# A graph layer on one core: node groups finished inside the edge loop, narrower count products, and a reordered first step

## The edit

- Groups 0 to 10 of the 13 groups of four tiles are finished inside the loop, each in the second step after the one behind which no edge reaches its nodes (`FINISHED_IN`). A new check on the data guards that. Groups 11 and 12 are finished at the end.
- The own term now comes from three bf16 products of the parts with a negated identity (`turn`); all three parts of `W` are accumulated in one bank of PSUM (`finish_tile`), and VectorE then does the bias, the relu and the addition of `x` (`finish`).
- `x` is loaded again into `h` in steps 1 to 4, and finished groups are stored in the loop.
- `apply` runs on 137 and 95 columns rather than 140 and 98; the slack falls from 15 to 12.
- The edge rows of the first three blocks are requested ahead of the table's last large store.
- The first step takes its three counted blocks first, and spreads its 15 counts over 15 slots rather than 28.

```diff
-NC = {15: 140, 10: 98}
-SLACK = 15
+NC = {15: 137, 10: 95}
+SLACK = 12
+FIRST_ORDER = (0, 1, 2, 3, 4, 5)
+FIRST_EDGES = 3
+FIRST_COUNTS_TO = COUNTED[0] * J
-COUNTS = [[min(n * k // COUNTS_TO, n) for k in range(SPS * J + 1)] for n in TILES]
+COUNTS = [[min(n * k // (COUNTS_TO if i > 0 else FIRST_COUNTS_TO), n) for k in range(SPS * J + 1)] for i, n in enumerate(TILES)]
+STEP_NODES = SPS * SUB * N // E
+LAST_STEP = [-(-(t1 * P + EARLY_NODES) // STEP_NODES) - 1 for t0, t1 in GROUPS]
+FINISHED_IN = [i + 2 for i in LAST_STEP if i + 2 < STEPS]
+LATE = len(FINISHED_IN)
...
@@ sync
             for c in range(NCH):
                 sp.wait_ge(parts_ready, c + 1)
+                if c == NCH - 1:
+                    sp.wait_ge(ids_t, 6)
+                    for n in range(FIRST_EDGES):
+                        load_edges(n)
...
+                    if n % SPS == 3:
+                        i = n // SPS
+                        if 1 <= i <= len(XCH):
+                            load_x(i - 1)
+                        if i - 2 in FINISHED_IN:
+                            store(FINISHED_IN.index(i - 2))
@@ scalar
-                        if c == TILES[i] // 2 and i % 2 == 0:
-                            copy_turned(i // 2)
+                        if c == TURNED_AT and i in FINISHED_IN:
+                            copy_turned(FINISHED_IN.index(i))
+                for g in range(LATE, len(GROUPS)):
+                    copy_turned(g)
@@ vector
+            def finish(g):
+                t0, t1 = GROUPS[g]
+                rows = in_use(t1 - 1)
+                s = acc[0:rows, 0, t0 * P:t1 * P].rearrange("p (t f) -> p t f", f=F)
+                dve.wait_ge(group_done, g + 1)
+                dve.tensor_tensor(s, sum_bank(g)[0:rows, 0:(t1 - t0) * F].rearrange("p (t f) -> p t f", f=F),
+                                  b_all[0:rows, :].unsqueeze(1).to_broadcast([rows, t1 - t0, F]), ALU.add).then_inc(group_read, 1)
+                dve.wait_ge(group_read, g + 1)
+                c = max(c for c in range(len(XCH)) if XCH[c][0] <= t0)
+                dve.wait_ge(x_back[c], 32 if XCH[c][1] == NT else 16)
+                hg = h[0:rows, t0:t1, :]
+                dve.scalar_tensor_tensor(out=hg, in0=s, scalar=0.0, in1=hg, op0=ALU.max, op1=ALU.add).then_inc(out_ready, 1)
...
-                    if i % 2 == 1:
-                        own_term(i // 2)
+                        if p == 1 and i - 1 in FINISHED_IN:
+                            finish(FINISHED_IN.index(i - 1))
@@ tensor
+            def turn(g):
+                t0, t1 = GROUPS[g]
+                if g < LATE:
+                    pe.wait_ge(group_read, g)
+                for k in range(t1 - t0):
+                    for m in range(PARTS):
+                        last = pe.matmul(turn_bank(g)[:, k * P:(k + 1) * P], parts[:, t0 + k, m, :], minus_eye[:, :],
+                                         start=m == 0, stop=m == PARTS - 1)
+                last.then_inc(turned, 1)
+            def finish_tile(g, k):
+                t0, t1 = GROUPS[g]
+                if k == 0:
+                    pe.wait_ge(turn_copied, g + 1)
+                if k < t1 - t0:
+                    t, rows = t0 + k, in_use(t0 + k)
+                    o = sum_bank(g)[0:rows, k * F:(k + 1) * F]
+                    pe.matmul(o, staged_tiles(g)[:, k, 0:rows], wt[:, 0, :], start=True, stop=False)
+                    pe.matmul(o, acc[:, 0, t * P:t * P + rows], wt[:, 2, :], start=False, stop=False)
+                    last = pe.matmul(o, acc[:, 1, t * P:t * P + rows], wt[:, 1, :], start=False, stop=True)
+                    if k == t1 - t0 - 1:
+                        last.then_inc(group_done, 1)
...
-                        if p == 1 and i % 2 == 0:
-                            turn_rows(i // 2)
-                        if p == 1 and i % 2 == 1:
-                            own_product(i // 2)
+                        if i in FINISHED_IN:
+                            g = FINISHED_IN.index(i)
+                            if p == 0:
+                                pe.wait_ge(apply_added, LAST_STEP[g] + 1)
+                                pe.wait_ge(subs_added, SPS * (LAST_STEP[g] + 1))
+                                turn(g)
+                            if p >= SPS - FB:
+                                finish_tile(g, p - (SPS - FB))
                 open_apply(STEPS - 1)
+                for g in range(LATE, len(GROUPS)):
+                    turn(g)
                 apply(STEPS - 1, 0, NT * PARTS)
...
-            pe.wait_ge(sums_ready, 1)
-            for g, (t0, t1) in enumerate(groups):
...
-                    pe.matmul(o, acc[:, 0, t * P:t * P + rows], wt[:, 2, :], start=True, stop=False)
-                    last = pe.matmul(o, acc[:, 1, t * P:t * P + rows], wt[:, 1, :], start=False, stop=True)
+                pe.wait_ge(sums_ready, 1)
+                for g in range(LATE, len(GROUPS)):
+                    for t in range(FB):
+                        finish_tile(g, t)
```

More of the change, by code:

```diff
@@ L63 @@
 GATHERS = GATHER0[STEPS]
-TURNS = 13
 assert SUBS * SUB == TAIL0
@@ L72 @@
 PARTS = 3
-NC = {15: 140, 10: 98}
-SLACK = 15
+NC = {15: 137, 10: 95}
+SLACK = 12
 CLEAR = {n: v - 2 * SLACK for n, v in NC.items()}
-CB = max(NC.values())
+CB = 127 + CW
+assert CB >= max(NC.values())
 CLEARED_AT = 4
@@ L87 @@
 CHOTS = 5
-TURN = 4
-assert TURN * TURNS >= NT
+EARLY_NODES = 80
+TURNED_AT = 2
 APPLY_FROM, APPLY_TO = 2, (SPS - 1) * J
 COUNTS_TO = SPS * J - 2
+FIRST_COUNTS_TO = COUNTED[0] * J
 LOAD_AT = 2
 APPLY = [min(max(NT * PARTS * (k - APPLY_FROM) // (APPLY_TO - APPLY_FROM), 0), NT * PARTS) for k in range(SPS * J + 1)]
-COUNTS = [[min(n * k // COUNTS_TO, n) for k in range(SPS * J + 1)] for n in TILES]
+COUNTS = [[min(n * k // (COUNTS_TO if i > 0 else FIRST_COUNTS_TO), n) for k in range(SPS * J + 1)] for i, n in enumerate(TILES)]
 GW = 448
@@ L105 @@
 FB = 4
[L106 to L110, removed]
+GROUPS = [(t, min(t + FB, NT)) for t in range(0, NT, FB)]
+STEP_NODES = SPS * SUB * N // E
+LAST_STEP = [-(-(t1 * P + EARLY_NODES) // STEP_NODES) - 1 for t0, t1 in GROUPS]
+FINISHED_IN = [i + 2 for i in LAST_STEP if i + 2 < STEPS]
+LATE = len(FINISHED_IN)
+assert len(set(FINISHED_IN)) == LATE and LATE == len(GROUPS) - 2 and SPS * SUB * N % E == 0
+XCH = ((0, 12), (12, 24), (24, 36), (36, NT))
 def gnn_program(nc, x, src, dst, edge, W, b, out):
@@ L129, in gnn_program @@
         parts = sb("parts", [P, NT, PARTS, F], BF16)
-        staged = sb("staged", [P, TURN, F], FP32)
+        staged = sb("staged", [P, FB + 1, F], FP32)
+        minus_eye = sb("minus_eye", [P, P], BF16)
         counts_flat = sb("counts", [P, 2 * HI * CB], BF16)
@@ L144, in gnn_program @@
         gaps = sb("gaps", [ROWS, TPR], FP32)
-        offs_far = sb("offs_far", [1, 2, STEPS], FP32)
+        offs_far = sb("offs_far", [1, 3, STEPS], FP32)
         ident = sb("ident", [P, P], FP32)
@@ L176, in gnn_program @@
         tile_base = lent[0:1, 4 * ROW:4 * ROW + TPR * ROWS].bitcast(I32)
-        minus_eye = gathered[:, 0, 0, 0:P]
         offs = gathered[:, 1, :, :].rearrange("p j f -> p (j f)").bitcast(FP32)[0:1, 0:TPR * ROWS].rearrange("a (i t) -> a i t", t=SPS * J)
@@ L210, in gnn_program @@
         minus_ready = sem("minus_ready")
-        staged_ready, turned, turn_copied = sem("staged_ready"), sem("turned"), sem("turn_copied")
-        own_done, own_ready = sem("own_done"), sem("own_ready")
+        turned, turn_copied = sem("turned"), sem("turn_copied")
+        group_done, group_read, out_ready, stored = (sem(n) for n in ("group_done", "group_read", "out_ready", "stored"))
         h_stored = sem("h_stored")
@@ L236, in gnn_program @@
         g_dve = sem("g_dve")
-        x_back = [sem(f"x_back{c}") for c in range(2)]
-        last_done, last_sum, last_out, out_ready, stored = (sem(n) for n in ("last_done", "last_sum", "last_out", "out_ready", "stored"))
+        x_back = [sem(f"x_back{c}") for c in range(len(XCH))]
         def in_use(r):
@@ L260, in gnn_program, with turn_bank, sum_bank, staged_tiles @@
         g_zero = g_zero[0:1, :]
[L263 to L276, removed]
+        def turn_bank(g):
+            return turn_ps[:, :] if g < LATE else count_ps[:, g - LATE, :]
+        def sum_bank(g):
+            return turn_ps[:, :] if g < LATE else count_ps[:, g - LATE + 2, :]
+        def staged_tiles(g):
+            at = 0 if g <= LATE else FB
+            return staged[:, at:at + GROUPS[g][1] - GROUPS[g][0], :]
         def top(v):
             return v.bitcast(BF16).rearrange("p (n k) -> p n k", k=2)[:, :, 1]
+        def order(i):
+            return FIRST_ORDER if i == 0 else ORDER[COUNTED[i]]
         def sub_at(n):
             i, p = n // SPS, n % SPS
-            s = ORDER[COUNTED[i]][p]
+            s = order(i)[p]
             return i * SPS + s, s >= COUNTED[i]
@@ L290, in gather_of @@
             i, p = n // SPS, n % SPS
-            return GATHER0[i] + sum(s >= COUNTED[i] for s in ORDER[COUNTED[i]][0:p])
```

(134 more changed lines are left out.)

## What the kernel has to compute

```python
h = jnp.maximum(_layernorm(x, axis=-1), 0.0)
agg_src = jax.ops.segment_sum(h[src], dst, num_segments=N_NODES)
agg_edge = jax.ops.segment_sum(edge_features, dst, num_segments=N_NODES)
y = jnp.concatenate([h, agg_src, agg_edge], axis=1) @ W.T + b
out = x + jax.nn.relu(y)
```

## The kernel as it stood

| | |
|---|---|
| time, median of 3 runs | 684.33 us (683.28 to 685.27) |
| the profiled execution: time, span of the profile | 682.84 us, 681.0 us |
| busy share of the span | PE 89%, DVE 58%, ACT 46%, POOL 68% |
| gathers on POOL (L452): count, busy, idle before them by "issue" | 455, 440.0 us, 166.5 us |
| PE's waits, 60 to 640 us: for the join (L776) | 14.6 us in 36 waits |
| the same: for the first edge rows, for DVE's add (L761), for ACT's copies, for gathered rows | 7.7, 6.4, 6.0, 3.3 us |
| POOL's waits for PE, 120 to 630 us | 2.2 us |
| granted TensorE clock: 61 to 91 us, 91 to 110 us, 110 to 300 us | 0.50, 0.97, 1.00 |
| apply (L1014): matmuls with 140 and with 98 columns | 3822 in all |
| the last part's operations on DVE (L831, L834), 128x512 | 0.69 us each |
| the own term's addition in the loop (L700), 128x512 | 683 ns |

### Its profile

How to read it: one execution, slowest core, us unless ns; L and a number is a source line. 1 busy time by engine, 2 the same in 40 slices (tenths; PEclk the granted TensorE clock), 3 DMA queues, 4 the chain that set the end, 5 groups by cost and what they waited for, 6 DMA issues and landing times.

```text
span 681.0 us, 22507 instructions
## 1 busy us (share of the span) xinstructions
PE 603.6 (89%) x7838; PEld 548.6 (81%) x7838; DVE 394.8 (58%) x1484; ACT 310.9 (46%) x444; POOL 460.0 (68%) x473
## 2 busy tenths in 40 slices
PE   0674999999999999999989999999999998989996
PEld 0233898898888888889889888888888987888896
DVE  8855536636656466565564665646646556366346
ACT  2992534535345444454453544535445444344300
POOL 7303777777777777777777777777777777777500
PEclk9986579999999999999999999999999999899999
DMA  9247556656656666666665665566656656556654
GB/s 246 53 139 248 145 148 176 176 155 175 178 159 170 166 176 177 157 178 161 172 176 157 177 175 161 168 162 176 179 157 174 163 171 176 140 173 176 169 135 134
DMA packets 81662, 113.26 MB, mean 166 GB/s; under 512 B 23607, under 2 KB 53407, under 8 KB 81547
## 3 DMA queue, kind: packets, MB, share of 16 engines
q1 hardware_dynamic: 59173, 65.85, 32.7%
q0 software_dynamic: 21904, 44.88, 25.5%
q10 hardware_dynamic: 470, 1.06, 0.6%
HBM read 103.75 MB, written 8.00 MB: 164 GB/s over the span
## 4 chain that ended last, share of the span: by engine, by line
POOL 56%; issue 19%; PE 13%; ACT 5%; DMA 4%; DVE 2%; DVEq 1%; POOLq 0%; SPq 0%; ACTq 0%
POOL gathered L452 56%; PE apply_ps L1014 4%; ACT h L494 2%; PE win_ps L981 2%; DMA gathered<-h_table,gather_idx 2%; PE count_ps L1071 2%; PE count_ps L1072 2%; DMA h<-x 1%; PE count_ps L999 1%; ACT parts L497 1%; PE win_ps L987 1%; PE count_ps L861 1%; DMA h_table<-parts 1%; ACT counts L550 1%; ACT parts L478 0%
## 5 line engine op out<-in xcount | busy, mean ns | idle before, releaser
L452 POOL DMA_INDIRECT gathered<-h_table,gather_idx x455 | 440.0, 967 | 168.6 <-issue 166.5
L550 ACT CAST counts<-count_ps 128x600 f32 (+1 forms) x325 | 231.1, 711 | 319.8 <-PE count_ps L999 307.0
L1014 PE MATMUL apply_ps<-counts,parts 128*128 128x140 bf16 (+1 forms) x3822 | 293.9, 216 | 16.1 <-DVE acc L761 6.4
L1014 PEld LDWEIGHTS apply_ps<-counts,parts 128*128 128x128 bf16 x3822 | 246.5, 100 | 43.0 <-issue 15.5
L981 PE MATMUL win_ps<-hot,edge_rows 128*128 128x64 f32 x1560 | 256.2, 281 | 7.7 <-DMA edge_rows<-edge_attr 7.7
L981 PEld LDWEIGHTS win_ps<-hot,edge_rows 128*128 128x128 f32 x1560 | 219.7, 198 | 11.0 <-issue 7.9
L776 DVE TENSOR_TENSOR counts<-counts,count_ps 128x50 f32 x299 | 112.3, 376 | 185.1 <-ACT counts L550 168.0
L999 PE MATMUL count_ps<-hot_code,hot_lo 128*128 128x325 bf16 x650 | 148.8, 311 | 16.9 <-DVE counts L776 14.6
L743 DVE TENSOR_SCALAR hot_code<-iota_h,code_t 128x650 bf16<-128x650 f16 x325 | 132.7, 408 | 0.1
L742 DVE TENSOR_SCALAR hot_lo<-iota_h,lo_t 128x128 bf16<-128x128 f16 x325 | 87.8, 270 | 3.0 <-PE count_ps L999 3.0
L987 PE MATMUL win_ps<-hot,gathered 128*128 128x64 bf16 x1365 | 78.5, 194 | 3.4 <-DMA gathered<-h_table,gather_idx 3.3
(11 more groups left out here) (104 smaller groups left out, 204.5 us busy)
## 6 DMA issues: line engine op xcount, KB each, us to landing
edge_rows<-edge_attr SPq DMA_DIRECT2D x156, 320.0 KB
gathered<-h_table,gather_idx POOLq DMA_INDIRECT x455
h_table<-parts SPq DMA_DIRECT2D x5, 768.0 KB
out<-h SPq DMA_DIRECT2D x12, 256.0 KB
h<-x SPq DMA_DIRECT2D x5, 512.0 KB, 9.8
edge_rows<-x SPq DMA_DIRECT2D x1, 768.0 KB, 5.4
h_table<-parts SPq DMA_DIRECT2D x1, 576.0 KB
edge_rows<-x SPq DMA_DIRECT2D x1, 512.0 KB
```

The source lines that it names most:

```text
L452: pool.indirect_dma_start(gathered[:, slot, j, :], None, h_dram, bass.IndirectOffsetOnAxis(ap=gather_idx[:, g, j:j + 1], axis=0)).then_inc ...
L550: act.copy(o.rearrange("p (a q) w -> p a q w", a=2), count_ps[:, 2 * (k % 2):2 * (k % 2) + 2, 0:HALF].rearrange("p a (q w) -> p a q w", w= ...
L1014: last = pe.matmul(apply_ps[:, 0:n], parts[:, m // PARTS, m % PARTS, :], counts[:, i % 2, m // PARTS, 0:n], start=m == 0, stop=m == NT * P ...
```

## Expected

TensorE was taken to bound the loop: 21 us more there and 1 us for late turns, less 18.4 us at the end, 5 us for columns and 2.7 us at the start, made -4.1 us, so 680.0 us, range 673 to 687.

## Timing with the edit

New time over old: 1.0054, so slower.

The changed kernel takes 688.51 us (median of 10 runs, 685.98 to 690.50) beside 685.12 us for the kernel before: a ratio of 1.0054, 95% interval 1.0034 to 1.0074. It is slower by half a per cent. The profiled execution took 690.50 us and its span is 688.7 us, near the upper end of the runs, beside 682.84 us and 681.0 us before.

What follows compares the result with a forecast made beforehand.

Steps and rivals of the forecast that it cites:

- Moving the outputs is itself a wash, since TensorE has no room in the loop: Loop and end: finishing groups inside the loop adds 21 us there, nearly 1 us for late turns, and saves 18.4 us at the end.
- count TensorE's work: Loop: sizes the change by TensorE's added work, 0.235 us per float32 product and about 0.06 us per turn, 3.5 us a group.
- the sentence on the way to slower: Loop: `finish` holds VectorE 1.4 us, joins come late, TensorE waits in eleven steps, first step stays at 1.2 GHz: 688 us; slower 0.20.
- The end: From the last sum to the end: 27.4 us shrink to about 9 us with five tiles left, saving 18.4 us.
- The loop's products, with the late turns and less the columns: Loop: eleven groups at 3.5 us add 21 us, late groups' turns nearly 1 us, fewer columns take off 5 us.
- The columns: Products throughout: three columns less on 3822 products at 0.44 ns a column save 5 us.
- TensorE bounds the loop: Loop: TensorE waits 3.3 us for gathered rows, POOL 2.2 us for it; nearly level, and additions make TensorE the later.
- The start: Before the loop: edge rows issued about 2.7 us earlier start the loop by as much sooner; later gathers are wanted later.

## Looking back

### Why the prediction was wrong

The forecast was 680.0 us, 4.1 us less than before; measured were 688.5 us, slower by 0.5%. The main cause is this: finishing a group in the loop holds VectorE for 1.37 us without a break, in five steps with 15 counts TensorE then waits 1.7 us for a join, and behind four of these five waits its clock falls from 2.4 to 1.2 GHz for 3 to 7 us. With the same work on VectorE cut into four pieces of 0.4 us, one behind each of four blocks, and nothing else changed, the kernel took 678.3 and 676.1 us in two measurements, 0.8% and 1.15% less than the kernel before. Between the first and the last apply the undivided form kept TensorE busy for 12.5 us more with the same products, at a mean granted clock of 0.97 rather than 1.00, and idle for only 2.2 us more. By the clock in short windows, some 12 us of lost clock lie behind the four waits, and 1.7 us behind a wait for gathered rows at 138 us, before any group is finished. Put into the kernel before, with no further work for TensorE, such holds cost 9.2 us (692.8 us beside 683.6 us).

The step that failed is "Moving the outputs is itself a wash, since TensorE has no room in the loop", with the rule to "count TensorE's work". It counted products at the full clock and left VectorE's side out of the sum. The hold was seen (1.4 us, twice the own term's 0.68), but stood only in the sentence on the way to slower, as waits in eleven steps and a low clock in the first step. Of the ten steps of the loop that finish a group on VectorE, only the five with 15 counts had the wait, and it was behind these that the clock fell. What a wait of 1.7 us costs behind it stood nowhere: the profile shows 3 to 7 us at half speed. That the sentence's 688 us meets the measured 688.5 us is therefore luck in part.

On TensorE's clock the Trainium skill tells, in "TensorE: Matmul & The Clock Gate", section "A second HAM failure mode: psum-queue depth-cycling", of a kernel that cycles through banks of PSUM, idles briefly between groups of matmuls often enough that its clock goes down and up again, and loses throughput between the bursts. The trace agrees in kind: here single waits of 1.7 us stand ahead of counts, which need one of two pairs of banks freed by the join, and behind four of the five the granted clock is 0.50.

The other terms, one by one:

- The end: forecast 18.4 us saved; measured 18.8 us from the last sum to the end (27.4 to 8.6 us). Right.
- The loop's products, with the late turns and less the columns: forecast 17 us more. With the finishing in pieces the stretch between the first and the last apply grew by 9.4 us: TensorE was busy 14.8 us longer, but idle 5.4 us less (34.5 to 29.1 us). The work was sized nearly right; that TensorE would idle less was not seen.
- The columns: forecast 5 us saved, at 0.44 ns a column, the difference between products of two widths. That was too much: the last apply, 147 products at the full clock, took 6.53 us on 98 columns in the kernel before and 6.42 us on 95 in the changed one, 0.75 ns a product, which is 2.9 us for 3822 products. Put alone into the kernel before, 137 and 95 columns gave 685.6 us beside 683.6 us, no gain. There the gathers on POOL, which follow each other 0.30 us apart until 638 us, set the loop's end, and TensorE waited 3.9 us for the last. "TensorE bounds the loop" was too strong for the kernel before; the two were level, so taking work from TensorE alone brings nothing. In the changed kernel, where the last gather is issued by 648 us and the last apply starts at 672 us, the columns should count; that was not measured.
- The start: forecast 2.7 us earlier. Measured until the first apply: 2.5 us later. The early edge rows took 6.4 us from the request to the first product, where 3.7 us were enough before, and the gathers, which wait for the whole table, started 1.9 us later with the table's last large store now behind these requests. The counts in 15 slots then wait for their joins (4.0 us in the first step, 0.7 us before) and run at 1.2 GHz until 95 us (until 92 us before). The old first step in the changed kernel gained nothing (676.5 us against 676.1 us with the finishing in pieces), since it waits for those later gathers instead, 5.5 and 2.6 us.

So without the hold the kernel would have come out near the forecast: 5 to 8 us less than the kernel before were measured, where 4 us were forecast. But that is luck in part, since two errors cancel: in the profile with the finishing in pieces the loop grew by 7.6 us less than forecast, and the first apply came 3.6 us later rather than 2.7 us earlier. What made the kernel slower is one mechanism that was named, but priced as a risk and not in the sum.

Open is why the clock stayed up behind one of five equal waits (1.70 us at 587 us), and whether an unbroken hold at another place in the step would cost as much.

### What to carry to other kernels

When work moves into a loop that TensorE bounds, look at the engine that feeds TensorE as well: not whether it has time (VectorE was busy 58% of the span), but how long it is held in one stretch while a buffer waits to be freed. Cut such work into pieces as short as the slack of the buffers, or put it into the steps that have slack; the same 1.37 us caused no such wait in the steps with 10 counts. Price a TensorE wait with the clock behind it, which the granted clock in short windows shows, and compare busy time at equal numbers of matmuls to see how much of it there is.

### What the runs showed of the hardware

Waits of 1.67 to 1.92 us on TensorE were followed by a fall of the granted clock from 1.00 to 0.50 in most cases: seven of the nine waits of this length for a join in the changed kernel and in the kernel before with holds; one such fall cost 1.7 to 3.4 us, by the estimate from the windows. Waits for a join of 1.07 us (with the finishing in pieces), 1.16 us (the kernel before with holds) and 1.17 us (the changed kernel) were not followed by one. The time at 1.2 GHz was between 3 and 7 us each time, although TensorE was busy for 3.94 to 4.00 us of 4 us in the windows shown.

Also unexpected: requests for edge rows placed ahead of a large store took 6.4 us until the first product that needs them in the changed kernel, against 3.7 us behind all stores in the kernel before.
